# Query 0's attention output: probabilities as the stationary operand in four column strips

**Trace summary.** The page is one execution under the profiler, slowest core; times in us unless marked ns, Lnnn a source line. Parts: engine busy times, 40 slices in busy tenths (PEclk is TensorE's granted clock), DMA queues, the critical chain, the costliest instruction groups (busy, mean ns, idle before and its releaser), DMA issues.

```text
span 1084.9 us, 19581 instructions; the slowest of 8 cores (1080.0 to 1084.9 us)
## 1 busy us (share of the span) xinstructions
PE 1041.8 (96%) x7009; PEld 606.3 (56%) x7009; DVE 439.0 (40%) x831; ACT 363.6 (34%) x686; POOL 276.4 (25%) x295
## 2 busy tenths in 40 slices
PE   3899999999999999999999999999999999999995
PEld 1454454554554444444444544588888888844442
DVE  2756666678741112222111111245455545533231
ACT  3755666688731111111011110022222222244251
POOL 1014335654310000010144422110001000067653
PEclk9899999999989999999999999999999999999997
DMA  9681112242028642210254564144565534088532
GB/s 225 204 186 23 21 20 16 9 65 54 2 61 152 109 88 40 39 21 1 78 146 126 135 152 141 59 94 87 104 117 94 92 71 79 2 186 191 176 107 88
DMA packets 34061, 99.24 MB, mean 91 GB/s; under 512 B 8107, under 2 KB 8107, under 8 KB 31280
## 3 DMA queue, kind: packets, MB, share of 16 engines
q0 software_dynamic: 17216, 67.47, 31.9%
q1 hardware_dynamic: 16464, 29.93, 9.0%
q10 hardware_dynamic: 288, 0.58, 0.2%
HBM read 124.99 MB, written 22.05 MB: 136 GB/s over the span
## 4 chain that ended last, share of the span: by engine, by line
PE 90%; DMA 3%; DVE 2%; issue 1%; ACT 1%; DVEq 0%; SPq 0%; POOL 0%; ACTq 0%; POOLq 0%
PE pb L587 11%; PE pb L550 11%; PE pb L560 11%; PE pb L480 10%; PE pb L517 10%; PE pb L337 9%; PE pb L492 9%; PE pb L514 5%; PE pb L343 3%; DMA hT<-x 2%; PE pb L392 2%; PE pb L413 1%; PE pb L311 1%; PE pb L349 1%; PE pb L425 1%
## 5 line engine op out<-in xcount | busy, mean ns | idle before, releaser
L550 PE MATMUL pb<-xr,e 128*128 128x256 bf16 x1008 | 133.6, 273 | 0.9 <-DVE e L850 0.9
L560 PE MATMUL pb<-xr,e 128*128 128x256 bf16 x1008 | 133.6, 273 | 0.0
L337 PE MATMUL pb<-xr,e 128*128 128x512 bf16 x512 | 129.9, 380 | 1.7 <-DVE e L657 1.7
L996 ACT ACTIVATE hT<-pb 128x256 bf16<-128x256 f32 x126 | 48.4, 384 | 228.2 <-PE pb L550 228.2
L480 PE MATMUL pb<-xr,gur 128*128 128x512 bf16 x512 | 121.5, 383 | 0.4 <-DVE e L690 0.4
L517 PE MATMUL pb<-e,hT 128*128 128x512 bf16 x512 | 115.7, 379 | 0.0
L492 PE MATMUL pb<-xr,gur 128*128 128x512 bf16 x448 | 106.6, 381 | 0.0
L550 PEld LDWEIGHTS pb<-xr,e 128*128 128x128 bf16 x1008 | 98.6, 98 | 12.8 <-issue 1.2
L560 PEld LDWEIGHTS pb<-xr,e 128*128 128x128 bf16 x1008 | 98.6, 98 | 11.4
L1051 POOL TENSOR_TENSOR misc<-misc 128x512 bf16<-128x512 bf16 x64 | 74.2, 1159 | 117.5 <-ACT misc L966 117.4
L819 DVE TENSOR_TENSOR hT<-hT,pb 128x512 bf16<-128x512 bf16 x56 | 38.5, 688 | 157.0 <-PE pb L492 157.0
(11 more groups left out here) (150 smaller groups left out, 1293.6 us busy)
## 6 DMA issues: line engine op xcount, KB each, us to landing
e<-GUr POOLq DMA_DIRECT2D x16, 1024.0 KB, 8.8
gur<-GUs POOLq DMA_DIRECT2D x16, 512.0 KB, 6.8
misc<-x SPq DMA_DIRECT2D x32, 256.0 KB, 3.2
z<-misc SPq DMA_DIRECT2D x32, 256.0 KB, 2.2
hT<-x SPq DMA_DIRECT2D x12, 512.0 KB, 6.6
e<-Wqk POOLq DMA_DIRECT2D x8, 512.0 KB, 10.1
e<-Ds POOLq DMA_DIRECT2D x2, 2048.0 KB, 18.0
e<-Dr POOLq DMA_DIRECT2D x8, 512.0 KB, 9.7
```

Source lines behind the costliest of these rows:

```text
L337: mm = pe.matmul(bank[:], wqk[it % 2][:, 0 if kind == "q" else 1, i, :], xnT[:, i, 512 * n:512 * (n + 1)], start=(i == 0), stop=(i == 7))
L550: mm = pe.matmul(pb[GB[n % 4]][:, 0:GSLOTS], wts[:, 0, td, :], xs(td, GSLOTS * g, GSLOTS * (g + 1)), start=(td == 0), stop=(td == 7))
L560: mm = pe.matmul(pb[UB[n % 4]][:, 0:GSLOTS], wts[:, 1, td, :], xs(td, GSLOTS * g, GSLOTS * (g + 1)), start=(td == 0), stop=(td == 7))
```

**Timings so far.**

| | before |
|---|---|
| time, median of 3 runs | 1086.39 us (1085.91 to 1086.47) |
| profiled execution, span of its slowest core | 1084.9 us |
| spans of the 8 cores | 1080.0 to 1084.9 us |
| TensorE matmul busy | 1041.8 us, 96% of the span |
| VectorE busy | 439.0 us, 40% |
| ScalarE busy | 363.6 us, 34% |
| chain that ended last, share on TensorE | 90% |

**Reference program.**

```python
xn = _layernorm(x)
Q, K, V = split_heads(xn @ Wq.T + bq), ...          # 16 heads of 64
local = (cols <= rows) & (rows - cols <= 128)
glob  = (rows < 1) | (cols < 1)                      # rows < 1: query 0 sees every key
scores = jnp.where(local | glob, QK^T / 8, -1e9)
out = softmax(scores) @ V                            # row 0 of it is what the change computes
x = x + out @ Wo.T + bo + ffn(xn)                    # ffn: two routed experts and a shared one
```

**Patch.**

`P0` becomes 32 columns wide for each key tile (16 heads and 16 columns that are set to 1) and moves into `misc`. In `row0_out` it is the stationary operand, 32 columns of it loaded into one of four strips of 32 columns of the array; V's 192 columns of a head pair are streamed. Each strip works on another head pair, writing its own 32 partitions of bank 7, so four pairs go side by side, in two halves. The result has heads on the partitions, of which only a pair's own two rows are wanted. VectorE scales them by the reciprocal of the ones column, two transposes of 128 columns turn them, and four copies pick the column of each pair's heads.

```diff
-    P0 = S("P0", [128, 16, 16], BF16)
+    P0 = part(misc, 11264, [16, 32])
+    row0 = K0z
...
-            for h in range(NH):
+            for half in range(2):
                 for kt in range(16):
-                    lo = 192 * (h // 2) + 64 * (h % 2)
-                    mm = pe.matmul(pb[7][:, h:h + 1], V[:, kt, lo:lo + 128], P0[:, kt, h:h + 1],
-                                   start=(kt == 0), stop=(kt == 15))
+                    for j in range(4):
+                        it = 4 * half + j
+                        mm = pe.matmul(pb[7][32 * j:32 * j + 32, 192 * half:192 * half + 192], P0[:, kt, :],
+                                       V[:, kt, 192 * it:192 * it + 192], start=(kt == 0), stop=(kt == 15))
             mm.then_inc(o0_mm.sem, o0_mm.tick("out"))
+
+        def row0_transposes():
+            pe.wait_ge(o0_vec.sem, o0_vec.at("row"))
+            for half in range(2):
+                lo = 768 + 128 * half
+                mm = pe.transpose(pb[7].bitcast(BF16)[:, lo:lo + 128], row0[half][:], ident[:])
+            mm.then_inc(o0_mm.sem, o0_mm.tick("T"))
...
         def up(k):
             f, n = divmod(k, 4)
-            if k < 12:
-                if k >= 10:
-                    pe.wait_ge(o0_vec.sem, o0_vec.at("out"))
-            else:
+            if k == 11:
+                pe.wait_ge(o0_vec.sem, o0_vec.at("aT"))
+            elif k >= 12:
                 pe.wait_ge(u_vec.sem, u_vec.at(k - 4))
...
             if k == 7:
                 row0_out()
+            if k == 9:
+                row0_transposes()
...
         def row0_out():
             v.wait_ge(o0_mm.sem, o0_mm.at("out"))
-            v.reciprocal(den0[0:64, 0:16:2], pb[7][64:128, 0:16:2])
-            v.reciprocal(den0[64:128, 0:16:2], pb[7][0:64, 1:16:2]).then_inc(o0_vec.sem, o0_vec.tick("rec"))
+            v.reciprocal(den0[:, 0:2], pb[7][:, 64:384:192]).then_inc(o0_vec.sem, o0_vec.tick("rec"))
             v.wait_ge(o0_vec.sem, o0_vec.at("rec"))
-            for hh in range(2):
-                rows = slice(64 * hh, 64 * hh + 64)
-                for half in range(2):
-                    o0_vec_op = v.tensor_mul(aTh[half][rows, :, 0], pb[7][rows, 8 * half + hh:8 * half + 8:2],
-                                             den0[rows, 8 * half:8 * half + 8:2])
-            o0_vec_op.then_inc(o0_vec.sem, o0_vec.tick("out"))
-            o0_vec.now[("aT",)] = o0_vec.value
+            for half in range(2):
+                heads = pb[7][:, 192 * half:192 * half + 192].rearrange("p (a b) -> p a b", a=3)[:, 0:3:2, :]
+                row = v.tensor_scalar(out=row0[half].rearrange("p (a b) -> p a b", a=2), in0=heads,
+                                      scalar1=den0[:, half:half + 1], scalar2=None, op0=ALU.mult)
+            row.then_inc(o0_vec.sem, o0_vec.tick("row"))
+
+        def row0_columns():
+            v.wait_ge(o0_mm.sem, o0_mm.at("T"))
+            for half in range(2):
+                for hh in range(2):
+                    rows = slice(64 * hh, 64 * hh + 64)
+                    lo = 768 + 136 * half + hh
+                    column = v.tensor_copy(aTh[half][rows, :, 0], pb[7].bitcast(BF16)[rows, lo:lo + 103:34])
+            column.then_inc(o0_vec.sem, o0_vec.tick("aT"))
...
             if k == 7:
                 row0_out()
+            if k == 8:
+                row0_columns()
...
+                if it == 0:
+                    s.wait_ge(set_pool.sem, set_pool.at("P0"))
                 s.activation(P0[:, :, 2 * it:2 * it + 2], fill_bank(key)[:, 0:32].rearrange("p (a b) -> p a b", a=16),
...
+                g.memset(P0.rearrange("p a b -> p (a b)"), 1.0).then_inc(set_pool.sem, set_pool.tick("P0"))
```

**After the run.** Run time went down by 0.64%.

The change takes the median from 1086.15 us to 1079.39 us, 6.76 us less; the ratio is 0.9936 with a 95% interval of 0.9922 to 0.995.

The account below looks back on a forecast made before the run. TensorE was taken to bound the kernel around the stage. 4.4 us from the stage and 2.4 us from the clock, less 0.2 us for transposes and extra work, made 6.6 us less: 1079.8 us, between 1078.0 and 1083.6.

Parts of the forecast that it names:

- TensorE bounds the kernel here, so the stage's time passes whole into the end: Around query 0's stage TensorE is busy 96% of the span, so time saved there comes off the end whole.
- Strips overlap as row tiles do: In the new stage four strips run at once, as 64-row tiles do: next start after 0.32 us, not 0.43 us.
- A pair of weight load and matmul takes 26 to 28 ns and sets the new stage at 3.5 us: In the new stage 128 pairs at that pace outlast 2.6 us of streaming; the stage gets 4.4 us shorter.
- The clock holds and returns 2.4 us: Behind the stage, sixteen 512-column matmuls took 5.8 us at half clock; near-constant streaming keeps full clock, saving 2.4 us.
- 7.9 us of the old stage are work: In the old stage 256 pairs of weight load and one-column matmul hold TensorE from 316.88 to 324.81, 7.9 us.
- Transposes, tile changes and VectorE cost 0.2 us: In the new stage two transposes, changes of tile shape and VectorE's extra work add 0.2 us on TensorE.
- Strips in turn with weight loads exposed: Rival: each load waits for the matmul before; stage 17 us, clock falls, 1095 us; slower by over 0.2% had 0.08.
- Strips in turn with hidden loads: Rival: strips run one after another, loads hidden; stage 10.4 us, even if the clock holds; within 0.2% had 0.08.
- Overlap with a fallen clock: Rival: strips of the new stage overlap but the clock falls; 1082.2 us, no chance of its own given.

**Why the prediction was right, and where a step of it was off.**

**The measured outcome and its main cause.** The kernel got 6.76 us faster (1086.15 to 1079.39 us, ratio 0.9936, 0.9922 to 0.995) because query 0's stage on TensorE, the engine that bounds this part of the kernel, fell from 7.47 to 2.76 us in the mean of the 8 cores, and the 16 matmuls behind it, run partly at 1.2 GHz before, from 5.64 to 3.46 us. Together that is 6.90 us. The stage is short because four strips of the array stream at once: with the same 128 weight loads and 128 matmuls ordered one strip after another it took 8.47 us in place of 2.75 us, and the kernel 1084.8 us.

**TensorE bounds the kernel here, so the stage's time passes whole into the end.** Right. 6.90 us came off the two stretches, and the mean span fell by 7.2 us.

**Strips overlap as row tiles do.** Right, and carried over from four row-tiled matmuls of the kernel before. A matmul every 21.5 ns against 82 to 83 ns between neighbours of one strip is a factor of 3.8. The Trainium skill, "TensorEngine Tiling (Array Packing)", section "Tiling Modes", says under "Key Properties" that "Different tiles can execute LdWeights and Matmul in parallel". The trace agrees, with these numbers.

**A pair of weight load and matmul takes 26 to 28 ns and sets the new stage at 3.5 us.** This is the step that was mis-sized. It took the pace of pairs with 128-column weight loads for a floor of any pair. The pair with a 32-column load ran at 21.5 ns, and at 14.8 ns when only 128 columns were streamed. The columns over four strips set the pace: 192 / 4 / 2.4 is 20 ns, and the stage took 2.75 us, 0.75 us less than predicted.

**The clock holds and returns 2.4 us.** The outcome was right: granted clock 1.00 in the stage and behind it, and the two steps behind it took the same 3.46 us on all cores. The size was that of one core; over eight cores it is 2.2 us. The reason given, that the array is nearly always streaming, is half of it. With its sum run three times over, the new stage streamed for up to 8.2 us and the clock stayed at 1.00 throughout, so it doesn't need to be short. But the old one-column stage, cut to 104 matmuls and 2.6 us, also held the clock behind it on five of eight cores, and the sixteen matmuls behind it took 4.08 us in the mean in place of 5.64 us. So 1.56 of the 2.18 us come with a short stage of the old kind too.

**7.9 us of the old stage are work.** The prediction counted the stage from its first weight load to the next gate and said that 256 pairs hold TensorE for it. But 256 pairs at its own 26 ns are 6.7 us, and the rest was not accounted for. On the core it read (core 6), 0.72 us of the rest was idle time before the last three matmuls. The mean over the cores was 0.71 us, and it went away when the weight loads that run beside the stage were moved behind it (6.60 us for the stage in place of 7.47 us). The sum held nevertheless, as no core has this idle time after the change.

**Transposes, tile changes and VectorE cost 0.2 us.** About right. The transposes took 0.11 us of TensorE, and no wait for VectorE's copies shows.

**The rivals.** Strips in turn with weight loads exposed, 17 us and 1095 us, did not come about, and not even the order that forces strips in turn exposes the loads: its 82 to 83 ns a matmul are what 192 columns take at 2.4 GHz, 80 ns, and little more. Strips in turn with hidden loads, 10.4 us and no gain, is what that order was meant to be; it came out at 8.47 us and 1084.8 us, as strips overlap where one follows another. Overlap with a fallen clock, 1082.2 us, did not come about on any of the eight cores.

**The sum is closer than its terms.** 6.6 us were predicted and 6.76 us measured, but partly by luck. The new stage was priced 0.75 us too long and the old one 0.4 us too long (7.9 us against 7.47 us in the mean), so that the stage's gain of 4.4 us was 0.3 us too small (4.71 us), and the clock's 2.4 us was 0.2 us too large.

**What to carry to other kernels.**

A stage of many one-column matmuls pays a 128-column weight load for each; make the small operand the stationary one, put it into strips, and go round the strips from one matmul to the next, for the order alone is worth a factor of three (8.47 against 2.75 us here). Price a light stage on TensorE with what follows it, too: 2.2 us of this gain lay in matmuls that weren't touched. And read the idle time named "issue" on all cores before taking a stage's length for its work, since a burst of short instructions can wait for its own instructions. Count the weight loads beside the matmuls when doing so: a matmul without a record looks like idle time.

**What the runs showed of the hardware that was not expected.**

- With the strips taken in turn, four matmuls of a new strip start beside the last four of the old one, so even strips in turn took 66 ns a matmul in the mean (8.47 us / 128), not 80.
- A pair of weight load and matmul has no one pace: 26 ns with a 128-column load and one column, 21.5 ns with a 32-column load and 192 columns in four strips, 14.8 ns with 128 columns in four strips. Which part of the 26 ns is the load's width was not tried apart.
- Short instructions can outrun their supply. With the new stage run three times over, TensorE stood idle at a spacing of 256 instructions, 1.4 to 5.3 us each time, and went on 2.2 to 2.6 us after the start of a 16 KB packet of the instruction queue. In the kernel before, this idle time came only where the packet started behind the first packets of the weight loads (five cores of eight); in the repeated stage the shorter stretches of 1.4 to 1.7 us came though the packet started ahead of them.
- A stage of 2.6 us of one-column matmuls made the clock fall behind it on three of eight cores and not on five, in one and the same execution.
